# Graph network and mixture layers on one core: the place of two TensorE waits in the first edge pass

## The chip, the core and the metric

The kernel runs on one core of a Trainium2 chip. The metric is the time of one execution on the device, in microseconds (us). The engines are called by the profile's names: PE is TensorE (PEld its weight loads), ACT is ScalarE, DVE is VectorE, POOL is GpSimd, and SPq is the queue of SyncE, which issues most of the DMA transfers.

## The reference

Four layers act on 3,125 nodes of 256 channels, each after a layer norm and each added to its input. The change lies in the third, a message-passing layer over 53,125 edges, whose core is

```python
row, col = ei[0], ei[1]
filt = silu(rbf @ Wf1 + bf1) @ Wf2 + bf2
msg = x[col] * filt
agg = segment_sum(msg, row, num_segments=x.shape[0])
h = silu(agg @ Wu1 + bu1) @ Wu2 + bu2
```

`rbf` has 20 numbers for each edge. The edges are sorted by `col` (the program's `dst`), so that the edges of a short stretch of the list all end in a few neighbouring nodes; `row` (`src`) is random. A batch norm over the nodes follows. The layers before it are an attention layer and an expert layer with routed tokens; the one after it is a dense mixture of eight experts.

## The kernel before, in words

The program is written engine by engine, with semaphores; nothing reorders it. The third layer has two edge passes. The first, `windows` in each engine's part, takes the edges in 104 blocks of 512 (`W_CHUNKS`), each block as 4 pairs of 128 edges (`WT`), and writes every message to a slot of the scratch tensor `msg_d` in device memory, sorted by source block. The second (`block_sum`) reads the sorted messages back and sums them. Buffers of a block alternate by its parity `b`.

What each engine does in the first pass, in the order of its code, for block c:

- **PE** (`window_chunk`, L1171) runs `window_pair(c, b, t)` for t = 0 to 3, and behind t = 0 and t = 2 one half of the hidden layer of block c+1 (`window_first`, L1144, two products, L1152). A pair is 8 products: six for the second filter layer from the high and low halves of the hidden values `eh` (L569, a helper), one that adds the bias (L1168), and one that multiplies the one-hot matrix `hot` by the 64 node rows `xws` of the block's window and so puts `x[col]` of each edge beside its filter in the same PSUM bank (L1169). Pair t uses bank t, so it also waits for the message of pair t of the block before (`msg_ready`).
- **ACT** (`window_chunk`, L1500) copies the node rows of pair t out of PSUM (`ends_x`, L1498), computes the two copies `eh_full` and `eh` of the hidden values of block c+1 (L1491, behind t = 0 and t = 2), and rounds the node rows of block c+1 (`xws`, L1480, behind t = 1).
- **DVE** (`window_chunk`, L2001) first copies the slot numbers into the message buffer (L1995). That copy waits until all four puts of block c-2 have landed, since there are two message buffers. Then come, in this order: message 0 (L1999); the low half of the hidden values of block c+1, first half (`eh`, L1989); message 1; the one-hot matrix of block c+1 (`hot`, L1979); message 2; the low half of the node rows of block c+1 (`xws`, L1984); the second `eh` of block c+1 (L1989); message 3. `hid_low`, `hot_ready` and `xw_low` count the eh, hot and xws instructions.
- **POOL** (`window_put`, L930) sends each message of 128 rows to its slots in `msg_d` with an indirect DMA (L933), as soon as the message is ready. Here such an instruction is called a put. There are 416.
- **SPq** loads the inputs of block c (`window_loads`, L726): three parts of `att3s` (L712), the broadcast of the end nodes `drow` (L717), and the window's node rows `xw`, twice (L724).

DVE's last instruction of the pass is `add_nodes` (L2030), one large addition. The second pass starts when all puts have landed (`block_loads`, L731).

Names of buffers and of semaphores are shared with the other path of the program: `hot_ready, xw_high, xw_low, hid_low = same_ready, filt_ready, sum_mm, sum_copied`, and `put` stands for the `xg_in` semaphores.

Of the kernel before, what the change touches and what calls it, by code (L numbers as in the profile page):

```python
# [122 lines left out]
def build(nc, A, out):  # L123
    with ExitStack() as ctx:
# [329 lines left out]
        hot_ready, xw_high, xw_low, hid_low = same_ready, filt_ready, sum_mm, sum_copied  # L454
# [35 lines left out]
        def warm(c, n):  # L490

            return not isinstance(c, int) or c >= n
# [70 lines left out]
        def three_passes(pe, dst, lhs, rhs, first=True, last=True):  # L563

            n = len(lhs) * len(PASSES)
            at = 0
            for l, r in zip(lhs, rhs):
                for i, j in PASSES:
                    ins = pe.matmul(dst, l[i], r[j], start=first and at == 0, stop=last and at == n - 1)  # L569
                    at += 1  # L570
            return ins
# [388 lines left out]
        def _(pe):  # L960
# [194 lines left out]
            def window_pair(c, b, t):  # L1155

                if t == 0:
                    pe.wait_ge(hid_low, c * NT + 1)
                    pe.wait_ge(xw_low, c + 1)
                    pe.wait_ge(hot_ready, c + 1)  # L1160
                elif t == WT // 2:
                    pe.wait_ge(hid_low, c * NT + 2)
                if warm(c, 1):
                    pe.wait_ge(msg_ready, (c - 1) * WT + t + 1)
                ts = slice(t * HALF, (t + 1) * HALF)
                three_passes(pe, bank[t][:, 0:D], [[eh2[b][h][:, k, ts] for h in range(2)] for k in range(KD)],
                             [[wf2s[:, h, k, :] for h in range(2)] for k in range(KD)], last=False)
                pe.matmul(bank[t][:, 0:D], one_row[:], b3s[:], start=False, stop=True)  # L1168
                pe.matmul(bank[t][:, D:2 * D], hot[b][:, ts], xws[b][:], start=True, stop=True).then_inc(pair_mm, 1)  # L1169

            def window_chunk(c, b, n, left):  # L1171
                for t in range(WT):
                    window_pair(c, b, t)
                    if left and t % 2 == 0:
                        window_first(c + 1, 1 - b, t // 2, next_n(b, n))
# [1025 lines left out]
```

## Time and profile before

| | us |
|---|---|
| median of 3 runs | 1763.14 |
| lowest, highest run | 1761.89, 1764.01 |
| the profiled execution, its own time | 1762.54 |
| its span | 1760.8 |
| first put to last put of the first edge pass | 472.63 to 1029.90 |

| engine | busy us | share of the span |
|---|---|---|
| PE | 1421.0 | 81% |
| DVE | 1162.9 | 66% |
| ACT | 992.2 | 56% |
| POOL | 627.6 | 36% |

The span is that of the instructions; the execution's own time is 1.7 us above it. The busy shares are means over stages of different kinds, and the first edge pass takes 557 of the 1760.8 us. The time of an instruction in a timeline is its start and its duration, both in us; "idle before" is how long its engine had nothing running ahead of it, and the name behind the arrow is what released it.

### The profile page before, as it was taken

The page shows a single profiled execution, that of the slowest core. Times are in us where ns is not written, and L with a number is a line of the kernel's source. Part 1 is how long each engine was busy: PE and PEld are TensorE (multiplying, and loading weights), DVE is VectorE, ACT ScalarE, POOL GpSimd, SP SyncE. Part 2 cuts the span into 40 slices and gives each one's busy share as a digit, 9 for nine tenths or more (in the row PEclk, how much of TensorE's full clock was granted, in tenths as well). Part 3 has the DMA queues.
Part 4 walks back from the last instruction along what each step waited for, and adds up shares of the span by engine and source line. Part 5 has one row for each costly group of instructions (what it writes and reads, how often), then busy time and mean ns, then how long its engine had stood idle before and what let it go on. Part 6 is the DMA issues. An engine that isn't in the chain of part 4 may idle for free.

```text
span 1760.8 us, 34245 instructions
## 1 busy us (share of the span) xinstructions
PE 1421.0 (81%) x9211; PEld 1290.5 (73%) x9211; DVE 1162.9 (66%) x2506; ACT 992.2 (56%) x1866; POOL 627.6 (36%) x577
## 2 busy tenths in 40 slices
PE   5233079995388888888888859999589999999998
PEld 3233069994388888888888848888467799999998
DVE  5866977876776767767667766666555555555555
ACT  1323056673377777777777724444436566666665
POOL 0470812224377777777777730000200100111100
PEclk9655579997699999999999979999769999999999
DMA  7850284363466666666666669885100000000002
GB/s 224 304 177 0 64 302 159 123 213 100 150 201 198 201 189 199 203 187 200 199 193 200 194 246 341 298 299 199 56 0 1 19 1 19 19 18 18 1 0 73
DMA packets 115744, 254.64 MB, mean 145 GB/s; under 512 B 26655, under 2 KB 63132, under 8 KB 109262
## 3 DMA queue, kind: packets, MB, share of 16 engines
q1 hardware_dynamic: 88960, 189.72, 33.9%
q0 software_dynamic: 26704, 63.96, 10.0%
q8 instruction: 36, 0.59, 0.1%
q14 instruction: 44, 0.36, 0.1%
HBM read 157.08 MB, written 98.21 MB: 145 GB/s over the span
## 4 chain that ended last, share of the span: by engine, by line
PE 63%; DVE 19%; issue 7%; ACT 5%; DMA 3%; POOL 1%; DVEq 1%; SPq 0%; ACTq 0%; POOLq 0%
PE psum L569 42%; PE psum L1185 6%; DVE msgs L1999 6%; PE psum L1114 2%; DVE xws L1984 2%; ACT eh L1491 2%; DVE stats L1624 2%; DVE xn L1635 2%; PE psum L1169 1%; DVE runs L1760 1%; PE psum L1168 1%; PE psum L1189 1%; PE psum L1188 1%; PE psum L970 1%; PE psum L981 1%
## 5 line engine op out<-in xcount | busy, mean ns | idle before, releaser
L933 POOL DMA_INDIRECT msg_d<-msgs x416 | 424.4, 1020 | 159.3 <-DVE msgs L1999 94.0
L569 PE MATMUL psum<-wf2s,eh 128*128 128x256 f32 x2496 | 374.1, 286 | 82.8 <-DVE xws L1984 82.6
L569 PEld LDWEIGHTS psum<-wf2s,eh 128*128 128x128 f32 x2496 | 326.8, 191 | 104.0 <-DVE msgs L1999 95.0
L2130 DVE TENSOR_TENSOR h<-h_full,h 128x500 fp32r<-128x500 f32 (+1 forms) x224 | 152.6, 685 | 181.2 <-ACT h L1603 181.2
L1498 ACT ACTIVATE ends_x<-psum 128x256 f32<-128x256 f32 x416 | 161.8, 389 | 142.6 <-PE psum L1169 138.2
L1603 ACT ACTIVATE h_full<-psum,shf,scl 128x500 f32<-128x500 f32 (+1 forms) x224 | 163.0, 728 | 126.0 <-PE psum L569 124.6
L949 POOL CAST dw<-dw_full 128x1536 fp32r<-128x1536 f32 x8 | 13.0, 1629 | 591.8 <-PE psum L569 364.2
L1999 DVE TENSOR_TENSOR msgs<-psum,ends_x 128x256 f32<-128x256 f32 x416 | 174.3, 419 | 63.4 <-ACT ends_x L1498 62.8
L1989 DVE TENSOR_TENSOR eh<-eh_full,eh 128x512 fp32r<-128x512 f32 x208 | 144.1, 693 | 79.7 <-ACT eh L1491 75.0
L1603 ACT ACTIVATE h<-psum,shf,scl 128x500 fp32r<-128x500 f32 (+1 forms) x224 | 162.4, 725 | 0.0
L569 PEld LDWEIGHTS psum<-dw,h 128*125 128x125 f32 x1200 | 149.6, 186 | 12.7 <-DVE x_sb L2151 7.4
L569 PE MATMUL psum<-dw,h 128*125 128x256 f32 x1200 | 157.6, 283 | 1.0 <-DVE x_sb L2151 0.5
L569 PE MATMUL psum<-xTs,dw 128*128 128x500 f32 (+1 forms) x672 | 149.2, 371 | 0.0
L569 PE MATMUL psum<-h,dw 128*128 128x500 f32 (+1 forms) x672 | 145.2, 365 | 0.0
L1491 ACT ACTIVATE eh_full<-psum,eps 128x512 f32<-128x512 f32 x208 | 142.5, 685 | 3.7 <-PE psum L1152 3.5
L1491 ACT ACTIVATE eh<-psum,eps 128x512 fp32r<-128x512 f32 x208 | 143.2, 688 | 0.0
L1185 PE MATMUL psum<-half_in,owner 128*125 128x256 f32 x500 | 118.3, 383 | 20.6 <-DVE owner L2022 20.6
L569 PEld LDWEIGHTS psum<-h,dw 128*128 128x128 f32 x672 | 121.9, 188 | 15.0
L569 PEld LDWEIGHTS psum<-xTs,dw 128*128 128x128 f32 x672 | 120.1, 191 | 13.4 <-ACT h L1603 0.2
L1169 PE MATMUL psum<-xws,hot 128*128 128x256 f32 x416 | 118.5, 285 | 0.0
L1168 PE MATMUL psum<-b3s,one_row 128*128 128x256 f32 x416 | 118.1, 284 | 0.0
L1185 PEld LDWEIGHTS psum<-half_in,owner 128*125 128x125 f32 x500 | 91.6, 189 | 33.3 <-issue 20.7
(249 smaller groups left out, 2546.6 us busy)
## 6 DMA issues: line engine op xcount, KB each, us to landing
half_in<-msg_d SPq DMA_DIRECT2D x50, 1161.0 KB
drow<-in_dst SPq DMA_DIRECT2D x104, 256.0 KB
w_full<-in_w SPq DMA_DIRECT2D x16, 1024.0 KB, 5.8
xw<-xn_d SPq DMA_DIRECT2D x208, 64.0 KB
msg_d<-zeros SPq DMA_DIRECT2D x25, 387.0 KB, 11.5
att3s<-att_high_d SPq DMA_DIRECT2D x208, 40.0 KB
msg_d<-msgs POOLq DMA_INDIRECT x416
rbf_full<-in_rbf_t SPq DMA_DIRECT2D x5, 832.0 KB, 13.2
```

The costliest lines, as they stand in the source:

```text
L569: ins = pe.matmul(dst, l[i], r[j], start=first and at == 0, stop=last and at == n - 1)
L933: pool.indirect_dma_start(msg_d, bass.IndirectOffsetOnAxis(ap=msgs[b][:, t, D + 1:MSG_ROW].bitcast(I32), axis=0), msgs[b][:, t, :], None, ...
L1114: ins = pe.matmul(bank[at + o][:, 0:hi - lo], w[:, k, o * HALF:(o + 1) * HALF], src[:, k, lo:hi], start=k == 0, stop=k == KD - 1)
L1168: pe.matmul(bank[t][:, 0:D], one_row[:], b3s[:], start=False, stop=True)
L1169: pe.matmul(bank[t][:, D:2 * D], hot[b][:, ts], xws[b][:], start=True, stop=True).then_inc(pair_mm, 1)
L1185: pe.matmul(bank[j % 2][0:P, 0:D], owner[i % NH][:, r, :].bitcast(F32), half_in[i % NB][:, r, 0:D], start=h == 0 and r == SPLIT, stop=False)
L1491: act.activation(dst[:, :, a * PART:(a + 1) * PART], src, ACT.Silu, bias=eps1[:, 2:3]).then_inc(hid_act, 1)
L1498: act.activation(ends_x[:, t, :], bank[t][:, D:2 * D], ACT.Copy).then_inc(ends_copied, 1)
L1603: act.activation(out_, bank[2 * layer + o][:, off:off + m], ACT.Relu, bias=bias, scale=scale).then_inc(done, 1)
L1989: dve.tensor_tensor(eh2[b][1][:, :, at], eh_full[:, :, at], eh2[b][0][:, :, at].bitcast(F32), ALU.subtract).then_inc(hid_low, 1)
L1999: dve.tensor_tensor(msgs[b][:, t, 0:D], bank[t][:, 0:D], ends_x[:, t, :], ALU.mult).then_inc(msg_ready, 1)
L2130: dve.tensor_tensor(dst[1][:, o, 0:m], h_full[layer][o][:, 0:m], dst[0][:, o, 0:m].bitcast(F32), ALU.subtract).then_inc(low, 1)
```

## The change

In `window_pair` the waits of pair 0 for the node rows (`xw_low`) and for the one-hot matrix (`hot_ready`) leave the top of the pair and stand directly ahead of the last of its eight products, the only one that reads them. The wait for the hidden values (`hid_low`) and that for the bank (`msg_ready`) stay at the top. Nothing is added or removed on any other engine.

```diff
                 if t == 0:
                     pe.wait_ge(hid_low, c * NT + 1)
-                    pe.wait_ge(xw_low, c + 1)
-                    pe.wait_ge(hot_ready, c + 1)
                 elif t == WT // 2:
                     pe.wait_ge(hid_low, c * NT + 2)
...
                 pe.matmul(bank[t][:, 0:D], one_row[:], b3s[:], start=False, stop=True)
+                if t == 0:
+                    pe.wait_ge(xw_low, c + 1)
+                    pe.wait_ge(hot_ready, c + 1)
                 pe.matmul(bank[t][:, D:2 * D], hot[b][:, ts], xws[b][:], start=True, stop=True).then_inc(pair_mm, 1)
```

On PE, the first pair of a block inside the loop stands like this before (`sum_copied` is `hid_low`, `same_ready` is `hot_ready`, `sum_mm` is `xw_low`):

```order
L1159 REGISTER_ALU [waits sum_copied]
L1164 ISA [waits same_ready,sum_mm]
L569 MATMUL psum<-wf2s,eh_00_138 128x256 [waits msg_ready]
L569 MATMUL psum<-wf2s,eh_00_138 128x256
L569 MATMUL psum<-wf2s,eh_01_139 128x256
L569 MATMUL psum<-wf2s,eh_00_138 128x256 x2
L569 MATMUL psum<-wf2s,eh_01_139 128x256
L1168 MATMUL psum<-b3s,one_row 128x256
L1169 MATMUL psum<-xws_150,hot_146 128x256
```

and like this with the change:

```order
L1162 ISA [waits sum_copied]
L569 MATMUL psum<-wf2s,eh_00_138 128x256 [waits msg_ready]
L569 MATMUL psum<-wf2s,eh_00_138 128x256
L569 MATMUL psum<-wf2s,eh_01_139 128x256
L569 MATMUL psum<-wf2s,eh_00_138 128x256 x2
L569 MATMUL psum<-wf2s,eh_01_139 128x256
L1166 MATMUL psum<-b3s,one_row 128x256
L1168 REGISTER_ALU
L1170 MATMUL psum<-xws_150,hot_146 128x256 [waits same_ready,sum_mm]
```

The seven products ahead of the last one no longer stand behind the two waits. On DVE, ACT, POOL and SPq the instructions and their order are the same.

## Rows read from the trace of the kernel before

**Rows 1.** The page, parts 1 and 5: busy time, and the group of the puts.
```profile
PE 1421.0 (81%) x9211; PEld 1290.5 (73%) x9211; DVE 1162.9 (66%) x2506; ACT 992.2 (56%) x1866; POOL 627.6 (36%) x577
...
L933 POOL DMA_INDIRECT msg_d<-msgs x416 | 424.4, 1020 | 159.3 <-DVE msgs L1999 94.0
```
**Rows 2.** Waits of PE, then of DVE: us in total, times, longest.
```profile
PE psum L569 <- DVE xws L1984: 82.6, 103, 6.2
...
DVE msgs L1995 <- DMA msg_d<-msgs: 20.7, 24, 3.2
```
**Rows 3.** Timeline, two undisturbed blocks: start, duration, engine, line, out<-in, count, idle before.
```profile
893.30 0.97 PE L569 MATMUL psum<-wf2s,eh 128*128 128x256 f32 x6 [0.66 <-DVE xws L1984]
...
894.23 0.28 PE L1169 MATMUL psum<-xws,hot 128*128 128x256 f32 x1
...
894.64 0.38 ACT L1498 ACTIVATE ends_x<-psum 128x256 f32<-128x256 f32 x1 [1.32 <-PE psum L1169]
...
898.01 0.42 DVE L1984 TENSOR_TENSOR xws<-xw,xws 64x256 fp32r<-64x256 f32 x1
...
898.56 0.97 PE L569 MATMUL psum<-wf2s,eh 128*128 128x256 f32 x6 [0.76 <-DVE xws L1984]
...
903.74 0.97 PE L569 MATMUL psum<-wf2s,eh 128*128 128x256 f32 x6 [0.66 <-DVE xws L1984]
```
**Rows 4.** Timeline of POOL: puts of an undisturbed block, after a gap, and behind it.
```profile
896.87 0.98 POOL L933 DMA_INDIRECT msg_d<-msgs  x1 [0.31 <-issue]
898.15 1.13 POOL L933 DMA_INDIRECT msg_d<-msgs  x1 [0.30 <-DVE msgs L1999]
899.59 0.98 POOL L933 DMA_INDIRECT msg_d<-msgs  x1 [0.30 <-DVE msgs L1999]
...
905.85 0.97 POOL L933 DMA_INDIRECT msg_d<-msgs  x1 [2.73 <-issue]
...
910.02 0.97 POOL L933 DMA_INDIRECT msg_d<-msgs  x1 [0.30 <-DVE msgs L1999]
...
915.12 1.10 POOL L933 DMA_INDIRECT msg_d<-msgs  x1 [0.30 <-DVE msgs L1999]
```
**Rows 5.** Timelines of DVE and of POOL in a block after another such gap.
```profile
630.77 0.17 DVE L1995 COPY msgs<-msg_slot 128x8 int32 x1 [3.15 <-DMA msg_d<-msgs]
...
631.23 0.68 DVE L1989 TENSOR_TENSOR eh<-eh_full,eh 128x512 fp32r<-128x512 f32 x1
...
632.16 0.48 DVE L1979 TENSOR_SCALAR hot<-drow,wstart 128x512 fp32r<-128x512 int32 x1
...
633.00 0.42 DVE L1984 TENSOR_TENSOR xws<-xw,xws 64x256 fp32r<-64x256 f32 x1
...
634.06 0.42 DVE L1999 TENSOR_TENSOR msgs<-psum,ends_x 128x256 f32<-128x256 f32 x1
...
626.23 1.19 POOL L933 DMA_INDIRECT msg_d<-msgs  x1 [0.30 <-DVE msgs L1999]
...
631.56 1.20 POOL L933 DMA_INDIRECT msg_d<-msgs  x1 [0.31 <-DVE msgs L1999]
633.06 1.20 POOL L933 DMA_INDIRECT msg_d<-msgs  x1 [0.30 <-DVE msgs L1999]
634.57 0.98 POOL L933 DMA_INDIRECT msg_d<-msgs  x1 [0.30 <-DVE msgs L1999]
```
**Rows 6.** Timelines: a put, and the slot copy that waited for its landing, twice.
```profile
924.37 0.98 POOL L933 DMA_INDIRECT msg_d<-msgs  x1 [0.30 <-issue]
...
927.39 0.17 DVE L1995 COPY msgs<-msg_slot 128x8 int32 x1 [0.51 <-DMA msg_d<-msgs]
...
764.36 0.97 POOL L933 DMA_INDIRECT msg_d<-msgs  x1 [2.37 <-DVE msgs L1999]
...
767.57 0.32 DVE L1995 COPY msgs<-msg_slot 128x8 int32 x1 [1.49 <-DMA msg_d<-msgs]
```
**Rows 7.** Timeline, the end of the pass.
```profile
1019.38 6.82 DVE L2030 TENSOR_TENSOR x_sb<-x_sb,xn 125x6400 f32<-125x6400 f32 x1
1019.48 7.56 POOL L933 DMA_INDIRECT msg_d<-msgs  x1 [0.30 <-DVE msgs L1999]
...
1029.90 0.98 POOL L933 DMA_INDIRECT msg_d<-msgs  x1 [0.30 <-issue]
```

## The prediction, made before the changed kernel ran

> **What bounds the kernel now.** I read the page first: PE is busy for 81% of the span, POOL for 36% [rows 1], which makes PE look like the bound. Then the waits. PE's largest is the one that the change moves: 82.6 us in 103 waits for the node rows `xws`, one wait a block [rows 2]. One of them is the start of the pass (6.2 us), so a usual block loses about 0.7 us there [rows 2, 3]. So far the change seems worth 70 us.
>
> The timeline of two blocks gives the pace: PE's first product of a block starts at 893.30, 898.56 and 903.74, so two blocks take 10.44 us and one 5.22 [rows 3]. It also gives the circle that PE, ACT and DVE run in: from PE's first product to the last product of pair 0, 0.93 us (893.30 to 894.23); from there to ACT's `ends_x`, 0.41; from there to the end of DVE's `xws`, 3.79 (894.64 to 898.43); from there to PE's next first product, 0.13. That is 5.26, the whole block.
>
> Then the timeline of POOL, which few would read at 36%. The page's mean of one put is 1020 ns, and its idle time, 159.3 us over 416 puts [rows 1], looks like room. It isn't: in an undisturbed block each put starts 0.30 us after the one before has ended, whatever the row names as releaser [rows 4]. A wait would come out in many lengths; a gap that is always 0.30 is POOL's own step from one put to the next. So a put costs 0.975 + 0.305 = 1.28 us, and the four puts from 910.02 to 915.12 took 5.10 [rows 4]. **POOL has 0.12 us of room in a block of 5.22.** The block's pace of PE and the full queue of POOL stand side by side: POOL is nearly the bound already.
>
> **Where POOL's last tenth goes.** Some puts are longer. The put at 898.15 takes 1.13, and DVE's `xws` had started just ahead of it, at 898.01, and ended at 898.43 [rows 3, 4]. The put at 631.56 takes 1.20: it starts while `eh` runs, 631.23 to 631.91. The put at 633.06 takes 1.20: it starts 0.06 us after `xws`, which ends at 633.42 [rows 5]. In all three the put ends 0.84 or 0.85 us after the end of that DVE instruction: 899.28, 632.76, 634.26. A put that starts while an `eh`, `xws` or `hot` of DVE is running thus begins its work only when that ends; one that starts ahead of it takes its usual 0.975. I read it as a lock that the two engines take in turn. Messages (L1999), whose first input is in PSUM, do not do this: the put at 896.87 stays at 0.98 [rows 4].
>
> The Trainium skill, page "SBUF — State Buffer", section "Who interferes with whom", says that a DVE `tensor_tensor` with both inputs in SBUF contends with GpSimd's reads only, and infers that the making of DMA descriptors is not held up by it. By that rule puts would never be longer behind `eh` and `xws`. The trace does not agree (1.20 us twice); I go by the trace and keep the rule as a rival.
>
> **The change, part by part.**
>
> 1. *PE starts pair 0 ahead of the node rows.* Seven products leave the circle: 0.93 of 5.26 us, so 4.33 is left. PE's own work becomes longer than the circle: 5.26 less its idle 0.76 is 4.50 us [rows 3]. Messages could come every 4.5 us.
>
> 2. *POOL can't take them.* It needs 5.10 us for four puts without a delay. From 5.22 to 5.10 over 103 blocks is 12 us: this is all that the change can gain, and of PE's 72 us the other 60 turn into waits elsewhere. The waits don't leave PE either, they end at the moved place or at the bank.
>
> 3. *What is late next.* Messages run ahead of puts until DVE's slot copy (L1995) waits for the landing of the puts two blocks back. This is a wait of 24 times now [rows 2]; I expect it in nearly every block. PE, ACT and the loads are then ahead, and DVE finds everything ready, as in the block of rows 5. Counted from the slot copy's start G: `eh` from 0.46 to 1.14, `hot` from 1.39 to 1.87, `xws` from 2.23 to 2.65, message 3 done at 3.71 [rows 5]. DVE then stands until the next landing.
>
> 4. *The phase that this sets.* The landing comes 2.04 us after the end of the block's fourth put (924.37 + 0.98 = 925.35, copy at 927.39) [rows 6]. Let that put end at 0, so G = 2.04. The next puts start at 0.305, 1.585 and 2.865. The third starts at G + 0.82, inside `eh`: it ends at G + 1.14 + 0.85 = G + 1.99. The fourth starts 0.305 later, at G + 2.295, inside `xws`, and ends at G + 2.65 + 0.85 = G + 3.50. The next landing is 2.04 after that. **A block takes 2.04 + 3.50 = 5.54 us**, and the circle closes on itself. The same pair of delays stands in rows 5: copy at 630.77, and the second of two long puts ends at 634.26, which is G + 3.49. There the landing had taken 3.35 us (627.42 to 630.77), so other puts were hit, and one block later PE's order let the pattern go. With the change nothing lets it go.
>
> 5. *Sum.* 5.54 - 5.22 = 0.32 us in some 100 of the 104 blocks (the first few fill the queue): +32 us. The gaps of POOL as the 2.73 us at 905.85 [rows 4] come three times now, 106 puts apart; the number of puts stays, and so do they: 0. The end of the pass: DVE's `add_nodes`, 6.82 us, holds one put for 7.56 [rows 7]. It did so before; a put more or less stands behind it, but each put is counted in the blocks: 0. The second pass and the other layers: 0, no instruction of theirs changes. The profiled execution took 1762.54 us, 0.6 below the median of the three runs; 1762.5 + 32 = **1795 us**.
>
> 6. *Bounds of the uncertain part, the landing.* With the rule of step 4 the block is 3.50 plus the landing, as long as the third put starts inside `eh` (up to G + 0.49 from the early side, a landing of 2.37). Landing 2.24, measured once [rows 6], gives 5.74 and +52; 2.37 gives 5.87 and +65. If only one put of a block is delayed, by the 0.22 of rows 5, it is 5.32 and +10. So the forecast's own range is 1773 to 1827; I take 2.04, since that row is of a stretch in which block follows block without a gap.
>
> **The rivals.**
>
> - *The landing is late and the puts slip between DVE's instructions: faster.* If the landing takes 2.8 us, the third put starts at G + 0.06, ahead of `eh`, the fourth at G + 1.34, ahead of `hot`, the next at G + 2.62, when `xws` is as good as done. Nothing is delayed and a block takes 5.10: 1762.5 - 12 = 1751 us. For it: landings of 3.35 exist [rows 5]. Against: that one followed a gap of POOL; the undisturbed one took 2.04. It decides from a landing of about 2.7 on. 0.14.
> - *There is no lock for `eh` and `xws`.* Then only POOL's floor counts, and the time is again 1751 us. This is what the page's rule would give. Rows 4 and 5 speak against it. 0.05.
> - *PE is the bound and all of its wait is won:* 0.7 x 103 = 72, 1690 us. It would need four puts in 4.5 us; none of the rows has them below 5.10. 0.02.
> - *The queue of POOL is full now and later alike,* and its delays add up to the same tenth as now, whatever the phase: 1762 us, no change. The same time comes out if the changed wait lands where PE would have stood anyway. 0.12.
> - *Only one delay a block:* 1773 us, slower. 0.10.
>
> **How the numbers follow.** Forecast 0.57, one delay 0.10: slower 0.67. No change 0.12. Late landing, no lock and PE's full gain: faster 0.21. A measurement of this kernel can tell about 0.2% (3.5 us) from no change, and only the case of "no change" lies inside. The range has to take in both signs: from 1751, where the floor of POOL is, to 1820, which cuts off landings above 2.3 us; outside lie these and the 1690, together below 0.2.
>
> **What would show it right.** POOL: two puts of 1.2 us or more in each block, the first starting inside `eh`, the second inside `xws`; blocks of 5.5 us; gaps of 0.30. DVE: the slot copy waits for `msg_d<-msgs` some 100 times, about 1.8 us each (5.54 less 3.71), and each next `eh` comes 0.46 after it. PE: the wait for `xws` stands at the last product of pair 0 (L1170), not at L569. Step 4 is wrong if the copy waits but puts stay at 0.98; step 3 if the copy doesn't wait; step 2 if four puts take less than 5.1.

## The result and the profile after

The changed kernel takes 1783.4 us, the median of four runs (1780.5 to 1786.5), beside 1763.6 for the kernel before, measured with it (1761.9 to 1764.1): a ratio of 1.0115, with an interval of 1.0098 to 1.0132. It is slower by 19.8 us. The profiled execution took 1780.51 us, with a span of 1778.7 (before 1762.54 and 1760.8). All medians here are of fast runs: one run, of the kernel before with `eh` from PSUM, took 1874.1 us at a lower granted clock and is left out.

The page's part 1 and its group of the puts, and then the waits (us in total, times, longest):

```profile
PE 1444.4 (81%) x9211; PEld 1313.4 (74%) x9211; DVE 1160.9 (65%) x2506; ACT 998.5 (56%) x1866; POOL 652.9 (37%) x577
...
L933 POOL DMA_INDIRECT msg_d<-msgs x416 | 449.7, 1081 | 151.5 <-issue 87.5
```
```profile
DVE msgs L1996 <- DMA msg_d<-msgs: 145.8, 89, 3.4
...
PE psum L569 <- DVE eh L1990: 55.8, 41, 1.9
...
PE psum L1170 <- DVE xws L1985: 19.2, 50, 2.6
```

PE's wait of 82.6 us for `xws` [rows 2] is gone from the top of the block. 19.2 of it stand at L1170, the moved place, and 55.8 us of waits for `eh` are new. DVE's slot copy waits 89 times for the landing of the puts two blocks back, 145.8 us, where it had waited 24 times for 20.7 us [rows 2]. The 416 puts are the same in number, but their mean went from 1020 to 1081 ns [rows 1]: 25.3 us more on POOL.

That is most of the account. From the first put to the start of the last, the pass takes 576.4 us (472.98 to 1049.33), before 557.3: 19.1 us more. Longer puts give +25.3. Two of POOL's three gaps (2.85, 2.37 and 2.73 us, the last in rows 4) are gone and the third has shrunk to 0.88; with 0.3 us lost at the start of the pass that gives -6.2. The sum is +19.1. The span of the two profiled executions grew by 17.9, so the pass accounts for all of it, and the rest of the program got no longer.

Which instruction lengthens the puts comes from the two traces by sorting the puts by the DVE instruction that they start in. Their time above 0.975 us is 20.9 us in an `eh` (before 1.9), 13.7 in an `xws` (before 10.0) and 3.4 in a `hot` (before 0.2). So most of the new time is `eh`'s. Over blocks 3 to 102 (counted from 0), 165 puts are longer than 1.0 us, before 96.

The granted TensorE clock of the pass also fell, which is a rival for the cause. The stretch of the pass in the changed kernel, and then before (the third column from the end is the granted clock):

```profile
473.00:1049.00 576.00, 492.92 (x3723) 471.59 (x3721) 390.03 (x931) 412.87 (x928) 448.67 (x415) 0.95 0.60 186
```
```profile
473.00:1030.00 557.00, 468.95 (x3721) 447.82 (x3720) 391.62 (x930) 406.37 (x928) 423.10 (x416) 0.99 0.62 192
```

Up to 1040 us the changed kernel has 13 stretches of 3.41 us at the lower level (0.5, or 1.2 GHz), each behind an idle time of PE of 1.0 to 1.9 us; before there were 2, behind 2.4 us. This did not make POOL wait: its 415 gaps sum to 127.6 us, 0.308 in the mean, the one of 0.88 included. So the lower clock isn't among the terms of the +19.1; whether it shifts the phase of some blocks isn't shown.

Two blocks of DVE and of POOL (timelines: start, duration, idle before and its releaser):

```profile
576.53 0.69 DVE L1990 TENSOR_TENSOR eh<-eh_full,eh 128x512 fp32r<-128x512 f32 x1
...
579.04 0.30 DVE L1996 COPY msgs<-msg_slot 128x8 int32 x1 [1.48 <-DMA msg_d<-msgs]
...
579.50 0.68 DVE L1990 TENSOR_TENSOR eh<-eh_full,eh 128x512 fp32r<-128x512 f32 x1
...
581.27 0.42 DVE L1985 TENSOR_TENSOR xws<-xw,xws 64x256 fp32r<-64x256 f32 x1
...
582.33 0.42 DVE L2000 TENSOR_TENSOR msgs<-psum,ends_x 128x256 f32<-128x256 f32 x1
585.82 0.17 DVE L1996 COPY msgs<-msg_slot 128x8 int32 x1 [3.08 <-DMA msg_d<-msgs]
...
586.28 0.68 DVE L1990 TENSOR_TENSOR eh<-eh_full,eh 128x512 fp32r<-128x512 f32 x1
...
590.01 0.17 DVE L1996 COPY msgs<-msg_slot 128x8 int32 x1 [0.48 <-DMA msg_d<-msgs]
```
```profile
575.44 1.11 POOL L933 DMA_INDIRECT msg_d<-msgs  x1 [0.30 <-DVE msgs L2000]
576.86 1.21 POOL L933 DMA_INDIRECT msg_d<-msgs  x1 [0.30 <-issue]
...
579.65 1.38 POOL L933 DMA_INDIRECT msg_d<-msgs  x1 [0.30 <-DVE msgs L2000]
581.33 1.21 POOL L933 DMA_INDIRECT msg_d<-msgs  x1 [0.30 <-DVE msgs L2000]
582.84 0.97 POOL L933 DMA_INDIRECT msg_d<-msgs  x1 [0.30 <-DVE msgs L2000]
584.12 0.97 POOL L933 DMA_INDIRECT msg_d<-msgs  x1 [0.30 <-issue]
585.39 0.98 POOL L933 DMA_INDIRECT msg_d<-msgs  x1 [0.30 <-issue]
586.68 1.14 POOL L933 DMA_INDIRECT msg_d<-msgs  x1 [0.30 <-DVE msgs L2000]
```

The copy starts at G = 579.04, and DVE then runs as in [rows 5]: `eh` at G + 0.46, `xws` at G + 2.23. The put at 579.65 starts inside `eh`, which ends at 580.18, and itself ends 0.85 us after that, at 581.03. The put at 581.33 starts 0.06 us behind the start of `xws` (581.27 to 581.69) and ends 0.85 us after its end, at 582.54. That is G + 3.50. The block's first put, at 576.86, was held as well, by the `eh` that runs from 576.53 to 577.22. Without that hold the third put would have started at 579.42, just ahead of `eh`.

The second block differs. Its landing is late: from 582.54 to the copy at 585.82 are 3.28 us, where the block ahead had 2.49 (576.55 to 579.04). Three puts start while DVE stands, and keep their usual 0.97. Only the fourth starts inside `eh` and ends at 587.82, G + 2.00. The ends of the fourth puts are 576.55, 582.54 and 587.82: **one block takes 5.99 us (2.49 + 3.50), the next 5.28 (3.28 + 2.00).** Over the pass some 50 blocks that wait have a landing of 1.7 to 2.7 us and take 5.65 in the mean, some 40 have 2.8 to 3.9 us and take 5.27; the mean of all is 5.49. Before it was 5.30, gaps included.

The two blocks shown aren't all kinds. Of blocks 3 to 102 of the changed kernel, 16 have no held put, 28 have one, 31 two and 25 three. Before, 92 of the 100 had just one, nearly always held by `xws`.

Which landing is late shows in the queue of loads. SPq's rows of `drow`, the broadcast of 256 KB:

```profile
577.31 0.37 SPq L717 DMA_DIRECT2D drow<-in_dst  x1
...
581.56 0.37 SPq L717 DMA_DIRECT2D drow<-in_dst  x1
...
587.85 0.37 SPq L717 DMA_DIRECT2D drow<-in_dst  x1
```

At 577.31 it is issued 0.76 us after the end of the put that the copy waits for, and at 587.85 at its end (587.82): landings 2.49 and 2.19. At 581.56 it is issued 0.98 us ahead of that end: landing 3.28. Over the changed kernel's pass, 37 waiting copies have their nearest `drow` issued more than 0.2 us ahead of that end, and 36 of them a landing of 2.75 us or more (median 3.19); of the 51 others 3 have one (median 2.20). Before, `drow` mostly came 0.5 to 1.0 us behind, and the landing took 2.03 in the median (2.04 in [rows 6]).

### The profile page after: what moved, and what is told of

Its sections match the earlier page's. It is cut to its first block, busy times and chain, and to the rows that moved or that the text cites. A ratio compares the mean times of both kernels' runs of the same rounds, so it can differ in the third digit from the quotient of the medians.

```text
span 1778.7 us, 34245 instructions
## 1 busy us (share of the span) xinstructions
PE 1444.4 (81%) x9211; PEld 1313.4 (74%) x9211; DVE 1160.9 (65%) x2506; ACT 998.5 (56%) x1866; POOL 652.9 (37%) x577
## 4 chain that ended last, share of the span: by engine, by line
PE 53%; DVE 17%; DMA 12%; issue 9%; ACT 4%; DVEq 1%; SPq 1%; POOL 1%; ACTq 0%; POOLq 0%
PE psum L569 32%; DMA msg_d<-msgs 10%; PE psum L1186 6%; DVE msgs L2000 3%; PE psum L1114 2%; DVE xn L1636 2%; DVE stats L1625 2%; PE psum L1170 2%; DVE runs L1761 1%; PE psum L1190 1%; PE psum L1189 1%; PE psum L970 1%; PE psum L1152 1%; PE psum L981 1%; DMA att_low_d<-rbf_low 1%
## 5 line engine op out<-in xcount | busy, mean ns | idle before, releaser
L933 POOL DMA_INDIRECT msg_d<-msgs x416 | 449.7, 1081 | 151.5 <-issue 87.5
L569 PE MATMUL psum<-wf2s,eh 128*128 128x256 f32 x2496 | 381.0, 290 | 55.8 <-DVE eh L1990 55.8
L569 PEld LDWEIGHTS psum<-wf2s,eh 128*128 128x128 f32 x2496 | 340.1, 198 | 65.1 <-DVE msgs L2000 58.0
L1990 DVE TENSOR_TENSOR eh<-eh_full,eh 128x512 fp32r<-128x512 f32 x208 | 143.8, 691 | 24.8 <-ACT eh L1492 20.7
L1170 PE MATMUL psum<-xws,hot 128*128 128x256 f32 x416 | 128.7, 309 | 19.3 <-DVE xws L1985 19.2
L1152 PE MATMUL psum<-att3s,w3s 84*128 84x256 f32 x416 | 92.3, 305 | 33.6 <-DVE b3s L1926 33.6
## 6 DMA issues: line engine op xcount, KB each, us to landing
rbf_full<-in_rbf_t SPq DMA_DIRECT2D x5, 832.0 KB, 13.7
```

The source lines that it names most:

```text
L933: pool.indirect_dma_start(msg_d, bass.IndirectOffsetOnAxis(ap=msgs[b][:, t, D + 1:MSG_ROW].bitcast(I32), axis=0), msgs[b][:, t, :], None, ...
L1152: ins = pe.matmul(hidden_bank(b, a)[:, k * PART:(k + 1) * PART], w3s[:, k * HALF:(k + 1) * HALF], att3s[b][:, a * PART:(a + 1) * PART], st ...
L1990: dve.tensor_tensor(eh2[b][1][:, :, at], eh_full[:, :, at], eh2[b][0][:, :, at].bitcast(F32), ALU.subtract).then_inc(hid_low, 1)
```

## The experiments

Six edits gave nine kernels, and the changed kernel was measured a second time. Each ratio is to the kernel before as measured beside that kernel (medians 1762.7 to 1764.7). The two kernels without puts ran once each. The mean block is taken from the ends of the fourth puts of blocks 2 to 101, POOL's gaps included; without puts, from the starts of `xws`.

| kernel | us (runs) | ratio to before | mean block, us | puts busy, us | slot copy waits, us (times) |
|---|---|---|---|---|---|
| before | 1763.6 (4) | | 5.30 | 424.4 | 20.7 (24) |
| changed | 1783.4 (4) | 1.0115 [1.0098, 1.0132] | 5.49 | 449.7 | 145.8 (89) |
| changed, again | 1783.2 (4) | 1.0114 [1.0097, 1.013] | 5.49 | 448.2 | 143.3 (84) |
| before, no puts | 1745.0 (1) | | 5.23 | | |
| changed, no puts | 1674.5 (1) | | 4.52 | | |
| before, `eh` and `xws` cut | 1747.9 (4) | 0.9918 [0.9903, 0.9932] | 5.15 | 413.8 | 168.2 (91) |
| changed, `eh` and `xws` cut | 1747.4 (4) | 0.9901 [0.9885, 0.9918] | 5.15 | 413.4 | 226.3 (98) |
| changed, `xws` cut | 1771.3 (4) | 1.0054 [1.004, 1.0069] | 5.39 | 434.7 | 154.7 (78) |
| changed, messages held back | 1778.1 (4) | 1.0068 [1.0048, 1.0088] | 5.50 | 448.1 | 109.9 (62) |
| before, `eh` from PSUM | 1758.8 (7) | 0.9976 [0.9965, 0.9987] | 5.25 | 418.6 | 39.2 (48) |
| changed, `eh` from PSUM | 1749.9 (6) | 0.9928 [0.9916, 0.994] | 5.20 | 418.0 | 119.7 (76) |
| changed, `drow` to 16 partitions | 1760.4 (10) | 0.9987 [0.9978, 0.9997] | 5.27 | 428.1 | 156.8 (100) |

### Without puts, before and changed: what the moved waits are worth to PE

The puts are left out; POOL only raises their semaphores, and the second pass reads other data of the same size (a second edit, not shown).

```diff
-                pool.indirect_dma_start(msg_d, ...).then_inc(put[b][t], 16)
+                pool.sem_inc(put[b][t], 16)
```

> The kernel before, with POOL's 416 puts left out (POOL only counts them as landed; the second pass reads a stand-in tensor of the same size, so its sums are not the reference's). Theory (PE, ACT and DVE run in a circle of 5.26 us through the node rows, beside POOL): the pace stays at 5.15 to 5.3 us a block, no slot copy waits for a landing. Rival (POOL's puts already set the pace before the change): it falls well below 5.2.

> The changed kernel with the same puts left out. Theory: seven products leave the circle and nothing holds DVE back, so a block takes 4.4 to 4.6 us, some 70 us less than with the waits at the top; the change does what it says on PE. Rival (the moved wait only turns into another wait on PE, ACT or DVE): 5.2 us a block, as before.

Measured: 1745.0 and 1674.5 us. The one line of `xws` in either trace gives the pace (count, duration in ns, first and last start); before, and then changed:

```profile
L1983 DVE TENSOR_TENSOR xws<-xw,xws x104: 422/423/423, 467.9 to 1006.8; 64x256 fp32r<-64x256 f32 x104
```
```profile
L1984 DVE TENSOR_TENSOR xws<-xw,xws x104: 422/423/424, 468.3 to 933.8; 64x256 fp32r<-64x256 f32 x104
```

538.9 us over 103 blocks are 5.23, and 465.5 are 4.52. Without the puts the change is worth 70.5 us. So it does what it says, and what takes the gain and more away is the path through the puts: their place in POOL's queue, their landing, or both, which this edit doesn't separate.

### `eh` and `xws` cut short, in the changed kernel and in the one before

Both subtractions write 8 columns a part instead of all (0.17 us each, where less than 0.15 was expected); PE takes the high half of the hidden values where it took the low one. The low halves of both are thus left out or stale, while the number of products is the same.

```diff
-                dve.tensor_tensor(xws[b][low], xw[b][low], ...)
+                dve.tensor_tensor(xws[b][low, 0:8], xw[b][low, 0:8], ...)
...
+                at = slice(a * PART, a * PART + 8)
                 dve.tensor_tensor(eh2[b][1][:, :, at], eh_full[:, :, at], ...)
```

> The changed kernel, with DVE's eh and xws subtractions cut to 8 columns, so that they last less than 0.15 us; PE takes the high half of the hidden values in place of the low one, and most of the low halves are left out of the result. hot stays at 0.48 us. Theory (a put that starts while eh or xws runs waits for its end): nearly all puts take 0.98 us, a block takes 5.10 to 5.2, about 1750 us in all. Rival (the puts are longer because of what the DMA queues carry, or of how full POOL's queue is): puts still mean 1.08 us and the block stays at 5.4 to 5.5, about 1783 us.

> The kernel before with eh and xws cut to 8 columns and the high halves of the hidden values in place of the low ones, as was done to the changed kernel. Theory (without the two long instructions the circle takes some 4.4 us and POOL's 5.11 is the bound with the waits in either place): 5.1 to 5.15 us a block, 1746 to 1750 us, the same as the changed kernel with this cut, so the change by itself then moves nothing. Rival (the waits at the top still hold PE, ACT and DVE): 5.2 us a block or more, 1755 us or more.

Measured: 1747.4 and 1747.9 us. The puts and the slot copy of the changed kernel with the cut:

```profile
L933 POOL DMA_INDIRECT msg_d<-msgs x416 | 413.4, 994 | 153.6 <-issue 117.5
```
```profile
DVE msgs L1997 <- DMA msg_d<-msgs: 226.3, 98, 4.1
```

The median block is 5.11 us, POOL's floor; the mean, with POOL's gaps and a few puts held by `hot`, is 5.15. The copy waits more than ever, 226.3 us, and that costs nothing: landings are late (median 2.98 us), yet with only a `hot` left to meet, nearly all puts go through at 0.97 (`hot` adds 1.6 us in all). **The wait for the landing is not the cost; what DVE's instructions do to the puts after it is.** With the two instructions short, the order of before reaches the floor as well (median block 5.115), as expected of its shorter circle, and the change moves nothing (1747.4 and 1747.9). The cut shortens DVE's work together with the hold on the puts, so it can't by itself say which of the two helped. The next edit can.

### `eh` read from PSUM, in the changed kernel and in the one before

ACT writes the full hidden values back into their PSUM bank instead of into `eh_full` in SBUF, and DVE's subtraction reads them there. The duration stays 0.69 us and nothing is left out; PE's next hidden layer waits for the subtraction (`hid_low`), since that still reads the bank.

```diff
-                for dst in (eh_full, eh2[b][0]):
-                    act.activation(dst[:, :, a * PART:(a + 1) * PART], src, ACT.Silu, bias=eps1[:, 2:3]).then_inc(hid_act, 1)
+                for dst in (eh2[b][0][:, :, a * PART:(a + 1) * PART], src):
+                    act.activation(dst, src, ACT.Silu, bias=eps1[:, 2:3]).then_inc(hid_act, 1)
...
-                dve.tensor_tensor(eh2[b][1][:, :, at], eh_full[:, :, at], ...)
+                dve.tensor_tensor(eh2[b][1][:, :, at], hidden_bank(b, a)[:].rearrange(...), ...)
...
-                    pe.wait_ge(hid_act, ((c - 2) * NT + a + 1) * 2)
+                    pe.wait_ge(hid_low, (c - 2) * NT + a + 1)
```

> The changed kernel with nothing left out; ACT writes the full hidden values in place into their PSUM bank (behind the rounded copy) and DVE's eh subtraction reads them there, so that it has one input in PSUM and one in SBUF, like the messages. Only hot and xws still have no input in PSUM. Theory (a put waits for DVE instructions without a PSUM input): puts that start inside eh keep 0.98 us, only some inside xws or hot are longer, a block takes 5.1 to 5.25 us, 1748 to 1762 us, faster than both kernels. Rival (a put waits for any long DVE instruction, or for eh because it writes much of SBUF): 5.4 to 5.5 us a block, 1778 us or more.

> The same edit on the kernel before. Theory: puts no longer wait for eh, but the circle through the node rows still takes about 5.26 us a block, so there is nothing to gain: 5.2 to 5.3 us a block, 1758 to 1768 us. Rival (the lock costs the kernel before as much as the changed one): 5.1 us a block, 1750 us.

Measured: 1749.9 us in the changed kernel, which is faster than both kernels of the case, and 1758.8 in the one before. Timelines of DVE and POOL in the first:

```profile
636.87 0.68 DVE L1990 TENSOR_TENSOR eh<-psum,eh 128x512 fp32r<-128x512 f32 x1
...
584.70 0.68 DVE L1990 TENSOR_TENSOR eh<-psum,eh 128x512 fp32r<-128x512 f32 x1
...
587.20 0.69 DVE L1990 TENSOR_TENSOR eh<-psum,eh 128x512 fp32r<-128x512 f32 x1
```
```profile
636.95 0.97 POOL L933 DMA_INDIRECT msg_d<-msgs  x1 [0.31 <-issue]
...
585.16 0.97 POOL L933 DMA_INDIRECT msg_d<-msgs  x1 [0.30 <-issue]
586.44 0.97 POOL L933 DMA_INDIRECT msg_d<-msgs  x1 [0.30 <-issue]
587.72 0.97 POOL L933 DMA_INDIRECT msg_d<-msgs  x1 [0.30 <-issue]
```

The puts at 636.95, 585.16 and 587.72 start inside an `eh` as long as ever and keep their 0.97 us. By the rule of step 4 the first would have ended 0.85 us after the `eh`, at 638.40, and so taken 1.45. In the whole trace 114 puts start inside an `eh`, and their mean is 0.975; in the changed kernel 93 do, with 1.20. With one operand moved, the same instruction holds nobody. The puts fall from 449.7 to 418.0 us, the time by 33.5. With the hold of `eh` gone, the change itself is worth 1758.8 - 1749.9 = 9 us, close to the 12 that step 2 gave as the most it could gain. In the kernel before the same edit brings 4 us only, as expected: there the circle of PE, ACT and DVE (5.23 us without puts) stands next. The edit also moves a write of ACT from SBUF to PSUM and one wait of PE. That DVE's read is what counts rests on the ends of the held puts, which follow the end of DVE's instruction within 0.03 us.

### `xws` alone cut, in the changed kernel

> The changed kernel with only xws cut to 8 columns (most of the low half of the node rows is left out of the result); eh and hot stay. Theory (two delays a block, one of them at xws): the delay at xws goes, that at eh stays, a block takes 5.25 to 5.4 us, 1762 to 1775 us. Rival (the delay only moves to another instruction, since the block closes on itself in whatever phase it finds): 5.45 to 5.5 us, 1780 us or more.

Only the first line of the cut above. Measured: 1771.3 us, puts at 434.7 us, so 15.0 of the 25.3 us go and 12 us of time. `eh` alone (from PSUM) takes 31.7 off the puts, `xws` alone 15.0, both together 36.3. They don't add up; each hold also sets where the next put starts, which may be why. Both have a part, `eh` the greater. The block, 5.39 us, lies at the upper end of the 5.25 to 5.4 expected.

### Messages held back, in the changed kernel

A message waits until POOL has come to the put two before it, and the second `eh` goes behind message 3.

```diff
+                if warm(c, 1) or t >= 2:
+                    dve.wait_ge(pool_passed, c * WT + t - 2 + 1 + EXPERTS * ROW_TILES)
                 dve.tensor_tensor(msgs[b][:, t, 0:D], ...)
...
-                    window_hidden_low(*nxt, 1)
                 window_message(c, b, 3)
+                if left:
+                    window_hidden_low(*nxt, 1)
```

> The changed kernel with nothing left out; DVE's message t of a block also waits until POOL has come to the put two places earlier, and the second eh stands behind message 3. So each eh, hot and xws starts some 0.4 us after a put has started and ends before the next one does. Theory (only the phase between puts and eh, xws, hot costs time): puts 0.98 us, a block of 5.10 to 5.2 us, 1745 to 1756 us, faster than both kernels. Rival (waits in DVE's row cost more than they save, or the puts are long for another reason): 5.4 us or more a block, 1780 us or more.

Measured: 1778.1 us. It missed: the block of 5.50 us is that of the rival. The edit didn't bring about the phase that it was made for. The run-ahead stayed: the copy still waits 62 times, and after it DVE meets the puts as before. DVE, and then POOL:

```profile
579.65 0.68 DVE L1990 TENSOR_TENSOR eh<-eh_full,eh 128x512 fp32r<-128x512 f32 x1
...
581.42 0.42 DVE L1985 TENSOR_TENSOR xws<-xw,xws 64x256 fp32r<-64x256 f32 x1
```
```profile
579.73 1.46 POOL L933 DMA_INDIRECT msg_d<-msgs  x1 [0.30 <-issue]
581.49 1.21 POOL L933 DMA_INDIRECT msg_d<-msgs  x1 [0.30 <-DVE msgs L2002]
```

Either put starts 0.07 or 0.08 us behind its instruction, and both are held. The wait holds messages back, but not `eh` and `xws` enough to put them between the puts. So the run doesn't test a kernel with the phase mended. The rival's other reason for long puts isn't needed: the rule of step 4 gives the end of 390 of the first 412 puts within 0.03 us. The 5 us that it won are not explained.

### `drow` to 16 partitions, in the changed kernel

From block 2 on the broadcast reaches 16 partitions instead of 128 (32 KB instead of 256), so most of the one-hot matrix comes from stale data; every instruction stays. It asks why the landing is late in every other block: `drow` beside the put, or else the delayed puts themselves and the loads of `xw`. The changed kernel ran again on the same chip.

```diff
-                sp.dma_start(drow[b][:], A["dst"][...].partition_broadcast(HALF)).then_inc(drow_in[b], 16)
+                rows_now = 16 if warm(c, 2) else HALF
+                sp.dma_start(drow[b][0:rows_now], A["dst"][...].partition_broadcast(rows_now)).then_inc(drow_in[b], 16)
```

> The changed kernel with the broadcast of the end nodes (drow) cut from 128 partitions to 16 behind the first two blocks, 32 KB in place of 256; the one-hot matrix is wrong for the other partitions. Theory (landings of 3 us come from puts whose transfer falls together with that of drow; a landing of 2.0 gives two delays in each block): slot copies wait for landings of 2.0 to 2.3 us only, both delays come in nearly every block, a block takes 5.5 to 5.6 us, 1785 to 1795 us, no faster in spite of the lighter queue. Rival 1 (the landing time is what the block waits for, so shorter landings make it shorter): below 5.4 us, 1775 us or less. Rival 2 (long landings come from the delayed puts themselves or from xw): landings of 3 us stay in half of the blocks.

> The changed kernel unaltered, on the chip of the run beside it, for a comparison there: 1780 to 1787 us, 5.49 us a block, puts of 1.08 us in the mean, landings from 2.0 to 3.6 us.

Measured: 1760.4 us, beside 1783.2 for the changed kernel again. DVE, and then POOL:

```profile
601.86 0.17 DVE L1997 COPY msgs<-msg_slot 128x8 int32 x1 [1.50 <-DMA msg_d<-msgs]
602.32 0.68 DVE L1991 TENSOR_TENSOR eh<-eh_full,eh 128x512 fp32r<-128x512 f32 x1
...
604.10 0.42 DVE L1986 TENSOR_TENSOR xws<-xw,xws 64x256 fp32r<-64x256 f32 x1
...
607.17 0.17 DVE L1997 COPY msgs<-msg_slot 128x8 int32 x1 [1.60 <-DMA msg_d<-msgs]
```
```profile
603.03 0.98 POOL L934 DMA_INDIRECT msg_d<-msgs  x1 [0.32 <-issue]
604.31 1.06 POOL L934 DMA_INDIRECT msg_d<-msgs  x1 [0.30 <-DVE msgs L2001]
605.67 0.98 POOL L934 DMA_INDIRECT msg_d<-msgs  x1 [0.30 <-DVE msgs L2001]
```

Late landings are gone: 87 of 102 lie between 1.70 and 1.85 us (605.37 to 607.17 is 1.80), and one alone is above 2.5. So the large `drow` is what they need. Held puts don't make them, since the fourth put is held in nearly every block here; nor does `xw`, which is loaded as before. The edit changes two things together, though: `drow` is also issued earlier, 1 us or more ahead of the put's end. The number that I had put down missed: the landing fell below the 2.0 us that I had taken it to keep, and the time is the one that rival 1 gave (below 5.4 us a block). After the fact, the prediction's own formula gives it. The third put starts at G + 1.17, just past `eh` (602.32 to 603.00), and is free; the fourth starts at G + 2.45 inside `xws` and ends 0.85 us after it, at 605.37: G + 3.51. A block is 3.50 + 1.75 = 5.25, and 5.27 was measured. The copy waits in 100 of 102 blocks. In 90 of 100 blocks only the fourth put is held, by `xws`; in 8 the third as well. The gaps of POOL are gone here as well.

## Why the prediction was right, and what was off

The forecast, slower by the phase between DVE and POOL, came about; the time lies within its own range, 12 us below its number.

- **Step 1, PE's gain.** Right, where nothing else binds: 4.50 us forecast for PE's own block, 4.52 measured without puts.
- **Step 2, POOL's floor of 5.10.** Right: the kernels with `eh` and `xws` cut have a median block of 5.11. No kernel with puts got below it.
- **Step 3, the slot copy waits.** Right in kind, 89 waits for some 100, with a mean of 1.64 us for 1.8. In 13 blocks of the pass it doesn't wait at all.
- **Step 4, the phase.** The rule (a put that starts while an `eh`, `xws` or `hot` runs ends 0.85 us after it) gives the end of 410 of the first 412 puts of the kernel before within 0.03 us, and of 403 after the change; eight of the other nine start less than 0.09 us behind DVE's instruction. That it is the instruction's operand in SBUF and not its place in time was shown by `eh` from PSUM. That the circle "closes on itself" was wrong, in two ways. It assumed one landing of 2.04 us. A put that is held ends later and then often behind the issue of the 256 KB of `drow`, its landing takes 2.8 to 3.9 us, the next puts slip forward by one instruction of DVE, and that block is short again (5.28). And it left the block's first put free. Behind a short block that put often starts inside `xws` or the second `eh` and is held: it is in 52 of 100 blocks, 37 of them behind a block of less than 5.4 us. The forecast pair, third put in `eh` and fourth in `xws`, came in 29 blocks, and in 24 of them the first put was held too. The forecast of 5.54 lies near the mean of 5.49 in part by luck: blocks of three holds (up to 5.99) and of none (5.10) stand on either side of it.
- **Step 5, the sum.** This is where the number failed, in two terms. The block: without POOL's gaps it takes 5.48 us and took 5.23, so +0.25 us and +25.3 in all, not +0.32 and +32. The gaps: "they stay: 0" was wrong, -6.2 us. 32 - 6.7 - 6.2 = 19.1. The end of the pass at 0 was right. `add_nodes` holds one put for 7.31 us, before 7.56 [rows 7], and one put more stands behind it. Timelines of DVE and POOL of the changed kernel:

```profile
1037.52 6.82 DVE L2031 TENSOR_TENSOR x_sb<-x_sb,xn 125x6400 f32<-125x6400 f32 x1
```
```profile
1037.88 7.31 POOL L933 DMA_INDIRECT msg_d<-msgs  x1 [0.31 <-DVE msgs L2000]
...
1049.33 0.99 POOL L933 DMA_INDIRECT msg_d<-msgs  x1 [0.31 <-issue]
```

- **Step 6, the bounds.** The landing was the right thing to leave uncertain, but the blocks were taken to be all alike. Nor does the bound of 2.37 hold, up to which the third put was to start inside `eh`: with the first put held it did so at 2.49 too.
- **Rival of the late landing.** Half right: late landings, of 2.75 us or more, exist in 39 blocks, and 15 of these have no held put, as it said, and take some 5.10. All 39 take 5.27 in the mean. It was worked out at 2.8 us alone; above 3.0 the fourth put starts inside `eh` and is held, in 20 of 28 blocks.
- **Rival of no lock, after the page "SBUF — State Buffer" of the Trainium skill, section "Who interferes with whom".** Refuted. The page infers that making descriptors isn't held up by a `tensor_tensor` with two inputs in SBUF; the trace disagrees, with 1.38 and 1.21 us for puts behind `eh` and `xws`. Its other rule, that an instruction with at most one input in SBUF and outside the two-port modes doesn't contend, is what `eh` from PSUM shows (0.97 us, 33.5 us off the time). `hot` has one input and does hold puts; whether it runs in a two-port mode no run here shows.
- **Rival of a full queue whose delays stay the same.** Refuted: the puts' time rose by 25.3 us.
- **Rival of one delay a block.** Its block, 5.32, isn't the mean; 28 of 100 blocks have one held put.
- **Rival of PE's full gain.** Real for PE, 70.5 us, but only where POOL has no puts.

Open: why POOL stands still for some 2.4 to 2.9 us ahead of puts 114, 220 and 326, 106 apart, and why two of these gaps go with the change (in its second trace too, where the third is 0.69), all three with the cut `drow`, and only in part with the other edits. Open too is why late landings are not tied to `drow` alone elsewhere: with `eh` and `xws` cut, 24 of 60 landings are 2.75 us or more although `drow` isn't issued more than 0.2 us ahead. `xws` from PSUM wasn't tried.

## What to carry to other kernels

An engine that is busy for 36% of the span can be the bound of a stage (in the pass POOL is busy for 76%, PE for 84%): look for a gap of one length (0.30 us here) ahead of each of its instructions, and count it as work. Before a wait is taken off an engine that isn't the bound, ask in which phase the others will then meet: here the freed engines ran ahead to a landing, and from there `eh` fell onto the puts that set the pace, where before it had mostly missed them. The cheap cure was one operand in PSUM, and only with it did the change pay: 1749.9 us, against 1762.7 for the kernel before beside it and 1783.4 for the change alone.

## What was unexpected of the hardware

- The hold has a direction. A put that starts ahead of DVE's instruction keeps its 0.97 us (a few took 1.03 to 1.07 where `eh` and `xws` were cut short); one that starts 0.09 us or more behind its start waits for its end in every trace here (1.38 us instead of 0.97 at 579.65). In between it depends: none was held up to 0.04 us behind, and behind `hot` none up to 0.084. There DVE's instruction is the longer one, `eh` 0.75 us instead of 0.69.
- `hot`, a `tensor_scalar` with one input, holds puts as well. In the changed kernel with `eh` from PSUM it adds 4.0 us to the puts, and `xws` 2.2.
- The time from the end of a block's last put to the slot copy that waited for it was 1.75 us in the median with 32 KB of broadcast near it. In the changed kernel, with 256 KB, it was 2.2 us in the median (1.7 to 3.4) where the nearest broadcast was issued at most 0.2 us ahead of the put's end, or later, and 3.2 (2.7 to 3.9) where it was issued 0.2 to 1 us ahead.
